# A graph polynomial filter on one NeuronCore: block 0 in three parts on two DMA queues, the masked last step on VectorE, 74-row transfers as 64 and 10, the order of the end

### What is the reference?

```python
def _laplacian(A):
    d = jnp.sum(A, axis=-1)
    dinv = 1.0 / jnp.sqrt(d)
    return A * dinv[:, None] * dinv[None, :]

def _poly(A, theta):
    t = jax.nn.sigmoid(theta)
    P = jnp.eye(N); seg = P
    for i in range(theta.shape[0]):
        seg = seg @ A
        P = P + seg * t[i]
    return P

S = _laplacian(_poly(_laplacian(adj), theta))
rank = jnp.argsort(jnp.argsort(-S, axis=-1), axis=-1)
S = S * jnp.where(rank < 4, 1.0, 0.0)        # the four largest of each row
y = (S @ x) @ W.T + b
out = layernorm(x + y, axis=-1)
```

### Which lines change?

- Block 0 of `adj` is loaded in two halves, the second now from ScalarE's DMA queue. ScalarE copies and sums columns 0 to 676 and 677 to 1023; VectorE sums columns 1024 to 1353 straight from the raw block, and ScalarE copies them after the sigmoid. VectorE, no longer ScalarE, makes the high part of tile 1's first left block, from the reciprocal and the gate; ScalarE, no longer GpSimd, makes the gated diagonal `t0_diag`; GpSimd, no longer VectorE, makes the first half of block 0's low part. Three warm-up products go.
- The masked step Y of tiles 0 and 1 is made by VectorE in three operations, behind the last block, no longer by GpSimd in four.
- The load of the last 74 rows of `adj` for the dot products is two transfers, of 64 and of 10 rows, and so is the last store (the 10 rows from ScalarE's queue).
- The last tile's chunks begin with columns 842 to 1353, so the diagonal falls in the first chunk, not the second. The addition of the final product stands ahead of the last gathered row's, not behind it.

```diff
@@ -37,18 +37,20 @@
 
     FINAL = 3
     CUT = FINAL * 128
-    LAST_CHUNKS = [(CUT, BANK), (CUT + BANK, N - CUT - BANK), (0, CUT)]
+    LAST_CHUNKS = [(N - BANK, BANK), (CUT, N - CUT - BANK), (0, CUT)]
     RING = 4
     LOADS = K + T + T - RING
     QS = 4
     GS = 3
     HALF = N // 2
+    THIRD = 2 * BANK
+    EVEN = 64
     Y_SPLIT = T // 2
     XW = N - 128 * Y_SPLIT
     PICKED = 768
     FIRST = 256 + 128 + 4
     HEAD = 6
-    WARM = 14
+    WARM = 11
 
     def rows(t):
         return 128 if t < T - 1 else LAST
...
 
+        def arrivals(n):
+
+            s = ring_slot(n)
+            split = n >= K + T - 1 and s == ring_slot(K + T - 1)
+            return 16 * sum(ring_slot(j) == s for j in range(1, n + 1)) + (16 if split else 0)
+
         def loads_of(k):
...
                     sp.wait_ge(lo_full, n - RING + 1)
+                    if n == RING:
+                        sp.wait_ge(first_lo, 1)
                 if n >= K:
                     k = n - K if n < K + T else LOADS - 1 - n
                     src = adj[k * 128:k * 128 + rows(k), :]
@@ -202,7 +214,11 @@
                 else:
                     src = adj[n * 128:(n + 1) * 128, :]
                 s = ring_slot(n)
-                sp.dma_start(a_ring[0:src.shape[0], s, :], src).then_inc(a_in[s], 16)
+                if n == K + T - 1:
+                    sp.dma_start(a_ring[0:EVEN, s, :], src[0:EVEN, :]).then_inc(a_in[s], 16)
+                    sp.dma_start(a_ring[EVEN:LAST, s, :], src[EVEN:LAST, :]).then_inc(a_in[s], 16)
+                else:
+                    sp.dma_start(a_ring[0:src.shape[0], s, :], src).then_inc(a_in[s], 16)
 
...
                 if k == Y:
                     sp.wait_ge(y_ready, 1)
                 elif k:
-                    sp.wait_ge(pair_hi, k + 1)
+                    sp.wait_ge(pair_hi, k)
                     if k < KW:
                         sp.wait_ge(pair_lo, k + 1)
                 sp.dma_start(pair_raw[:, k, 0, :], adj_t[2, :, k, :]).then_inc(third_in[k], 16)
...
 
             sp.dma_start(a_ring[:, 0, 0:HALF], adj[0:128, 0:HALF]).then_inc(half_in[0], 16)
-            sp.dma_start(a_ring[:, 0, HALF:N], adj[0:128, HALF:N]).then_inc(half_in[1], 16)
             sp.dma_start(keep[:, PICKED - 256:PICKED - 256 + FIRST], first).then_inc(first_in, 16)
...
             sp.dma_start(out[0:(T - 1) * 128, :].rearrange("(t p) c -> p t c", p=128),
                          h[:, 0:T - 1, :]).then_inc(stored, 16)
             sp.wait_ge(normed, T)
-            sp.dma_start(out[(T - 1) * 128:N, :], h[0:LAST, T - 1, :]).then_inc(stored, 16)
-            sp.wait_ge(stored, 32)
+            sp.dma_start(out[(T - 1) * 128:(T - 1) * 128 + EVEN, :], h[0:EVEN, T - 1, :]).then_inc(stored, 16)
+            sp.wait_ge(stored, 48)
...
                                      scale=b_scale[:, k:k + 1]).then_inc(pair_hi, 1)
 
+            act.dma_start(a_ring[:, 0, HALF:N], adj[0:128, HALF:N]).then_inc(half_in[1], 16)
             act.wait_ge(cleared, 1)
             nc.scalar.activation(unread_gate[:, :], to_rows[:, 0:2], ACT.Sigmoid)
-            for i in range(2):
-                half = slice(i * HALF, i * HALF + HALF)
+            for i, part in enumerate((slice(0, HALF), slice(HALF, THIRD))):
                 act.wait_ge(half_in[i], 16)
-                nc.scalar.activation(b_hi[:, 0, half], a_ring[:, 0, half], ACT.Copy,
-                                     accum_out=half_sum[:, i:i + 1]).then_inc(half_ready, 1)
+                nc.scalar.activation(b_hi[:, 0, part], a_ring[:, 0, part], ACT.Copy,
+                                     accum_out=part_sum[:, i:i + 1]).then_inc(part_ready, 1)
             act.wait_ge(first_in, 16)
             nc.scalar.activation(t_gate[:, :], th_sb, ACT.Sigmoid).then_inc(gate_ready, 1)
-            pair_high(0)
+            nc.scalar.activation(b_hi[:, 0, THIRD:N], a_ring[:, 0, THIRD:N], ACT.Copy).then_inc(part_ready, 1)
+            act.wait_ge(gate_ready, 1)
+            nc.scalar.activation(t0_diag[:, :], ident, ACT.Copy, scale=t_gate[:, 0:1]).then_inc(t0_ready, 1)
             for k in range(1, K):
...
             nc.scalar.activation(final_t, final_t_ps, ACT.Copy).then_inc(final_in, 1)
             deviation(T - 1, T)
+            act.wait_ge(normed, T)
+            act.dma_start(out[(T - 1) * 128 + EVEN:N, :], h[EVEN:LAST, T - 1, :]).then_inc(stored, 16)
...
                 nc.tensor.matmul(ps[:, 2 * SET:2 * SET + BANK], warm[:, 0:128], warm[:, 128:128 + BANK],
                                  start=True, stop=True)
-            pe.wait_ge(pair_hi, 1)
-            pe.wait_ge(half_ready, 2)
-            product(1, 0, at_hi, b_hi, start=True)
+            pe.wait_ge(first_hi, 1)
+            pe.wait_ge(part_ready, 2)
+            product(1, 0, at_hi, b_hi, CHUNKS[0:2], start=True)
+            pe.wait_ge(part_ready, 3)
+            product(1, 0, at_hi, b_hi, CHUNKS[2:3], start=True)
             pe.wait_ge(diag_hi, 1)
             product(0, 0, at_hi, b_hi, start=True)
             pe.wait_ge(pair_lo, 1)
             for m in range(2):
                 product(m, 0, at_lo, b_hi)
+            pe.wait_ge(first_lo, 1)
             pe.wait_ge(lo_full, 1)
             product(0, 0, at_hi, b_lo).then_inc(steps_done, 1)
             product(1, 0, at_hi, b_lo)
...
 
-            def scale_of(k):
-
+            def inverse_of(k):
                 nc.vector.reciprocal(rinv_k[:, k:k + 1], rowsum[:, k:k + 1]).then_inc(rinv_ready, 1)
                 dve.wait_ge(rinv_ready, k + 1)
-                if k == 0:
-                    dve.wait_ge(gate_ready, 1)
+
+            def scale_of(k):
                 nc.vector.tensor_tensor(b_scale[:, k:k + 1], rinv_k[:, k:k + 1], t_gate[:, 1:2],
                                         ALU.mult).then_inc(scale_ready, 1)
 
...
 
-            dve.wait_ge(half_ready, 1)
-            nc.vector.tensor_tensor(b_lo[:, 0, 0:HALF], a_ring[:, 0, 0:HALF], b_hi[:, 0, 0:HALF].bitcast(f32),
-                                    ALU.subtract)
-            dve.wait_ge(half_ready, 2)
-            nc.vector.tensor_tensor(rowsum[:, 0:1], half_sum[:, 0:1], half_sum[:, 1:2], ALU.add).then_inc(first_sum, 1)
+            dve.wait_ge(half_in[1], 16)
+            nc.vector.tensor_reduce(part_sum[:, 2:3], a_ring[:, 0, THIRD:N], AX.X, ALU.add).then_inc(part_summed, 1)
+            dve.wait_ge(part_summed, 1)
+            dve.wait_ge(part_ready, 2)
+            nc.vector.tensor_reduce(rowsum[:, 0:1], part_sum[:, :], AX.X, ALU.add).then_inc(first_sum, 1)
             dve.wait_ge(first_sum, 1)
+            inverse_of(0)
+            dve.wait_ge(gate_ready, 1)
+            nc.vector.tensor_scalar(at_hi[:, 1, 0, :], first_pair[:, 1, :], rinv_k[:, 0:1], t_gate[:, 1:2],
+                                    ALU.mult, ALU.mult).then_inc(first_hi, 1)
             scale_of(0)
             dve.wait_ge(scale_ready, 1)
             dve.wait_ge(t0_ready, 1)
             diagonal_half(0, first_pair)
+            dve.wait_ge(first_hi, 1)
             pair_low(0, first_pair, slice(1, 2)).then_inc(pair_lo, 1)
+            dve.wait_ge(part_ready, 3)
             nc.vector.tensor_tensor(b_lo[:, 0, HALF:N], a_ring[:, 0, HALF:N], b_hi[:, 0, HALF:N].bitcast(f32),
                                     ALU.subtract).then_inc(lo_full, 1)
             for k in range(1, K):
                 dve.wait_ge(hi_full, k)
+                inverse_of(k)
                 scale_of(k)
...
                                           ).then_inc(y_copied, 1)
 
+            y_raw, y_half = pair_raw[:, Y, :, :], at_hi[:, :, Y, :]
+            dve.wait_ge(pair_hi, Y)
+            nc.vector.tensor_scalar(y_raw, y_raw, b_scale[:, Y:K], tail_mask[:, 1:2], ALU.mult, ALU.mult
+                                    ).then_inc(y_masked, 1)
+            nc.vector.tensor_scalar(y_half, y_half.bitcast(f32), tail_mask[:, 0:1], None, ALU.mult).then_inc(y_masked, 1)
+            dve.wait_ge(y_masked, 2)
+            nc.vector.tensor_tensor(y_half, y_half.bitcast(f32), y_raw, ALU.add).then_inc(y_ready, 1)
+
             nc.vector.tensor_copy(degree[:, :], rowsum[:, 0:T]).then_inc(degree_ready, 1)
...
                     s = ring_slot(n)
-                    dve.wait_ge(a_in[s], 16 * sum(ring_slot(j) == s for j in range(1, n + 1)))
+                    dve.wait_ge(a_in[s], arrivals(n))
                     if k or i:
...
                 nc.vector.scalar_tensor_tensor(s, ps[0:p, n * BANK:n * BANK + cw], d[0:p, m:m + 1],
                                                row_vec[0:p, c:c + cw], ALU.mult, ALU.mult).then_inc(scaled, 1)
-                if n == 1:
+                if n == 0:
                     add_diagonal(m, T + n)
                 else:
...
                     if j:
                         dve.wait_ge(mixed, TOP * m + j)
+                    if m == T - 1 and j == TOP - 1:
+                        dve.wait_ge(final_done, 1)
+                        nc.vector.scalar_tensor_tensor(h[0:p, m, :], final_ps, e[0:p, m:m + 1], h[0:p, m, :],
```

(56 more changed lines are left out.)

### What did one profiled run look like?

How to read it: one execution, slowest core, us unless ns; L and a number is a source line. 1 busy time by engine, 2 the same in 40 slices (tenths; PEclk the granted TensorE clock), 3 DMA queues, 4 the chain that set the end, 5 groups by cost and what they waited for, 6 DMA issues and landing times. The chain is left out here.

```text
span 243.6 us, 3079 instructions
## 1 busy us (share of the span) xinstructions
PE 228.5 (94%) x1104; PEld 189.0 (78%) x1104; DVE 161.9 (66%) x289; ACT 79.2 (33%) x165; POOL 150.2 (62%) x156
## 2 busy tenths in 40 slices
PE   7799999589999999998999999999999999999961
PEld 2588888478888888886888888888888888866741
DVE  2699985206994308798097089779879925719884
ACT  5566845020900094202049109009008004020010
POOL 0029999980892049893017788788878878540560
PEclk9999999979999999999999999999999999999995
DMA  6999999326997134880460410410400010010130
GB/s 194 405 333 361 351 280 393 136 98 212 296 344 247 65 120 142 314 322 21 135 254 0 145 27 1 145 27 0 145 22 5 13 24 5 0 22 3 22 68 12
DMA packets 13578, 34.78 MB, mean 143 GB/s; under 512 B 3929, under 2 KB 7174, under 8 KB 13568
## 3 DMA queue, kind: packets, MB, share of 16 engines
q1 hardware_dynamic: 11760, 32.24, 37.7%
q0 software_dynamic: 1808, 2.42, 4.5%
HBM read 33.70 MB, written 0.96 MB: 142 GB/s over the span
## 5 line engine op out<-in xcount | busy, mean ns | idle before, releaser
L436 PE MATMUL ps<-b_hi,at_hi 128*128 128x512 f32 (+3 forms) x324 | 85.0, 368 | 1.2 <-ACT q L339 1.2
L436 PE MATMUL ps<-b_lo,at_hi 128*128 128x512 f32 (+4 forms) x270 | 73.5, 368 | 0.0
L436 PE MATMUL ps<-b_hi,at_lo 128*128 128x512 f32 (+4 forms) x270 | 73.4, 368 | 0.0
L436 PEld LDWEIGHTS ps<-b_hi,at_hi 128*128 128x128 f32 (+1 forms) x324 | 56.0, 184 | 12.2 <-ACT q L339 1.5
L587 DVE SCALAR_TENSOR_TENSOR keep<-a_ring,row_vec 128x1354 bf16<-128x1354 f32 (+1 forms) x22 | 38.9, 1766 | 29.4 <-DMA row_vec<-vec_dram 19.1
L807 POOL DMA_INDIRECT keep<-y_dram,top_at x40 | 43.0, 1074 | 22.1 <-DVE top_at L634 11.0
L436 PEld LDWEIGHTS ps<-b_lo,at_hi 128*128 128x128 f32 (+1 forms) x270 | 46.7, 184 | 8.8
L436 PEld LDWEIGHTS ps<-b_hi,at_lo 128*128 128x128 f32 (+1 forms) x270 | 46.8, 184 | 8.8
L318 ACT ACTIVATE at_raw<-at_raw,b_scale 128x128 f32<-128x128 f32 x87 | 26.3, 389 | 35.5 <-DMA at_raw<-in_adj_t 35.5
L698 DVE SCALAR_TENSOR_TENSOR h<-keep,coef,h 128x64 f32<-128x64 f32 (+1 forms) x44 | 16.0, 364 | 27.0 <-DMA keep<-y_dram,top_at 24.9
L780 POOL TENSOR_SCALAR at_raw<-at_raw,b_scale 128x128 f32<-128x128 f32 x9 | 7.9, 877 | 29.3 <-DMA at_raw<-in_adj_t 29.1
(11 more groups left out here) (116 smaller groups left out, 209.7 us busy)
## 6 DMA issues: line engine op xcount, KB each, us to landing
a_ring<-in_adj SPq DMA_DIRECT2D x26, 677.0 KB, 6.2
at_raw<-in_adj_t SPq DMA_DIRECT2D x8, 768.0 KB, 5.9
row_vec<-vec_dram SPq DMA_DIRECT2D x3, 677.0 KB, 4.0
at_raw<-in_pairs SPq DMA_DIRECT2D x11, 128.0 KB, 6.6
a_ring<-in_adj_tail SPq DMA_DIRECT2D x2, 677.0 KB, 9.1
at_raw<-in_adj_t SPq DMA_DIRECT2D x12, 64.0 KB, 6.3
a_ring<-in_adj SPq DMA_DIRECT2D x2, 338.5 KB, 3.2
keep<-y_dram,top_at POOLq DMA_INDIRECT x40, 2.4
```

What stands on the lines that cost most here:

```text
L436: mm = nc.tensor.matmul(ps[0:w, base + c:base + c + cw], left[:, b, k, 0:w], right[:, k, c:c + cw], start=(k == 0 and n == 0), stop=(k == ...
```

### How fast was the old version?

| quantity | us |
|---|---|
| median of 3 executions | 245.66 (245.08 to 248.49) |
| profiled execution: time; span | 245.64; 243.6 |
| TensorE busy; granted clock, mean | 228.5 (94%); 0.98 of full |
| VectorE, GpSimd, ScalarE busy | 161.9, 150.2, 79.2 |
| TensorE, warm-up products (14) | start 1.25, busy 5.20 |
| first real product; wait before it, on ScalarE's `at_hi` | 8.12; 1.7 |
| TensorE's wait on GpSimd's `at_hi` (L749) | 3.8 |
| TensorE's wait on ScalarE's evacuation (L339) | 1.2 |
| VectorE: last low part of the blocks (L499) | 39.00, for 1.57 |
| VectorE: row vector's arrival ends the idle time before `dots(0)` | 56.96 |
| last gather, four issues on GpSimd | 232.47 to 237.16 |
| store of the last 74 rows, issue | 241.59 |

### What did the forecast say?

TensorE was taken to bound the kernel until 234.6 us, before a short tail. Savings of 5.5 (masked step), 1.2 (second stop), 0.2 (start), 0.6 and perhaps 0.1 us (tail) summed to 7.6: 238.1 us, range 236.3 to 240.2.

### Did it help?

The kernel now needs 3.1% less time.

The changed kernel takes 237.18 us (median of 4 executions, 237.01 to 238.57), the kernel before 245.37 us in the same comparison: a ratio of 0.9689, with a 95% interval of 0.9636 to 0.9741. The profiled span falls from 243.6 to 235.5 us.

A forecast was written before the change was run, and what follows sets the result against it.

The forecast's parts named there:

- the masked step: Masked last step of tiles 0 and 1: moving it to VectorE ends TensorE's 4.14 us idle and slow restart; 5.5 us off.
- The second stop: TensorE's wait on tile 3's evacuation: the split 74-row load and earlier spread bring its chain some 12 us forward; 1.2 us off.
- the strongest way to the other side: If the 74-row load lands no earlier and VectorE's new work delays dot products, tile 3's evacuation returns the gain: near 246.6 us.
- The start: Before the first product: the second queue may bring the gate's data slightly earlier; 0 to 0.4 us, 0.2 taken.
- The tail: End of the run: diagonal and final addition leave the gather's path, 0.6 us; split store perhaps 0.1 us.
- The diagonal's 0.3 us: Last tile: the diagonal, 0.29 us and its gap, leaves the gather's path.
- The addition of the final product: End of the run: the final addition, 0.28 us and its gap, leaves the gather's path.
- The split store: Last store in two transfers: saves perhaps 0.1 us.
- The shorter warm-up: Before the first block: a longer pause after fewer warm-up products could lower the clock, costing 1 to 2 us.
- the two large terms: The 5.5 us taken off for the masked step and the 1.2 us for tile 3's evacuation.
- the small ones: The start's 0.2 us and the tail's 0.6 us, with perhaps 0.1 us for the split store.

### Why was the prediction right, and where its steps missed?

**The main cause.** In the changed kernel TensorE works without a break from its first real product to the last tile; what shortened the run is the end of two of its stops, 7.0 of the 8.1 us in the traces. The larger was at the masked last step of tiles 0 and 1. GpSimd made it in four operations that ended at 49.6 us, TensorE's weight loads stood idle for 4.14 us, and those after it were slow for a while (granted clock 0.50 from 51 to 53 us), which cost another 1.4 us. On VectorE the same work ends at 41.45 us, and TensorE passes without a gap: 5.58 us less up to tile 2. With only this step put back on GpSimd, the changed kernel took 243.21 us against 237.18, with a 4.2 us wait and the slow loads again. With the whole old start put back instead, it kept its gain, at 237.53 us. The prediction took off 5.5 us for the masked step; that step held.

**The second stop.** TensorE waited 1.2 us for the evacuation of tile 3 (ScalarE's copy of the finished tile, which frees its place for the next), which in ScalarE's program stands behind a square root that needs VectorE's dot products with all rows of the matrix. The prediction said that the split load of the last 74 rows, and the degree vector spread over all partitions earlier, bring this chain forward by some 12 us, and that the wait goes. The root moved from 114.20 to 102.52 us, the wait is gone, and this stretch gained 1.43 us for the 1.2 forecast (TensorE's weight loads had stood idle for 1.51 us). Of the load itself: with one transfer for the 74 rows VectorE waits 7 us for them, while the DMA engines are 15% busy and move 58 GB/s; with 64 and 10 rows there is no wait. The Trainium skill, in "DMA: Bandwidth & Descriptors", section "Why a DMA increments its semaphore by 16 and not by 1", says that such a transfer runs on the largest number of DMA engines up to 16 that divides its rows, which makes 2 for 74 rows, 16 for 64 and 10 for 10. The trace agrees: two engines of sixteen would be 12.5%, as an estimate, beside the 15% seen.

**The two cannot be added up one by one.** The prediction named as the strongest way to the other side that tile 3's evacuation takes the gain back. With the masked step alone moved, that happened in part: the kernel took 241.26 us where 245.18 was measured for the kernel before, TensorE's wait on the evacuation grew from 1.2 to 2.1 us, and the loads behind it lost 1.4 us to a lower clock. With the 74-row load whole in the otherwise changed kernel the wait was 3.0 us, the clock loss 1.4 us again, and the time 241.06 us. So putting back the masked step costs 6.0 us and putting back the whole load 3.9 us, together more than the 8.2 us of the change: the split load is worth most when the masked step no longer holds TensorE back. The prediction priced it at 1.2 us, and that was the wait seen next to the old masked step's stop.

**The start: the term was too small for the traces, and the gate's data no longer set the first product.** The prediction took 0.2 us, for gate data (the transfer that brings theta for ScalarE's sigmoid) that might come a little earlier by the second queue. They did, landing at 4.9 to 5.2 us in the four profiles with two queues and at 5.2 to 7.1 in the four with one. But with two queues the first half of block 0 came later, and the first product followed it, 2.7 us after ScalarE's first copy each time. The first product came 0.85 us earlier than in the profiled execution of the kernel before, and that is mostly the landing of one transfer there: the gate's took 5.5 us in it, and 3.6 in another profile with the same start. Under two queues the first product came at 7.0 to 7.3 us, under one, old and new start together, at 6.6 to 8.1. With both halves of block 0 back on one queue the time was 237.06 us, and with the whole old start back 237.53, beside 237.18. What the new start is worth by itself stays open: by the medians it is a third of a microsecond, but the ratio to the kernel before is lower with the old start, 0.9653 beside 0.9689, and neither difference is clear of the noise.

**The tail: one step held, one failed, one had the wrong sign.** The diagonal's 0.3 us (VectorE's addition of the diagonal to the last tile's second chunk, now done with the first) left the path to the gather, as forecast: the last gathers start 0.33 us sooner after the second chunk. The addition of the final product did not leave the path behind the gather, though the prediction credited about 0.3 us. The code puts the addition ahead of the last row's, but inside the same turn of the loop, behind the wait for that row; the prediction read the order of the additions and not that of the wait. With the wait moved behind the addition, the addition started 0.3 us sooner after the third row's, and the last one ended 0.2 us sooner. The split store was to save perhaps 0.1 us and cost 0.17: its issue takes 0.52 us on SyncE instead of 0.27, and from there the span ends after 2.18 us instead of 2.01. The other profiles agree: 2.0 us with the one store, 2.1 to 2.2 in five with the two.

**The shorter warm-up did no harm.** The pause between the warm-up and the first product was 1.68 us, against 1.67 before, and the first weight loads ran at the same speed, 0.53 us for three against 0.54.

The sum, 7.6 us, came near the 8.1 us of the traces because the two large terms were nearly right (6.7 us forecast, 7.0 in the traces). That the small ones nearly cancelled, 0.65 us too little at the start and about 0.5 us too much in the tail, was luck, and the more so as the start's part differs from execution to execution.

### What carries over to other kernels?

Price a stop of the bounding engine with the slow restart that may follow it, and ask which chain sets the next stop: a gain upstream is kept only as far as that chain moves too. Two parts that feed the same stop should be tried together as well as alone, since their worth alone does not add up. When an operation is moved ahead of another to leave a path, look where its wait stands, and before a start is compared in two traces, look at several to see how much a transfer's landing varies.

### What did the runs show of the hardware?

In the profiled executions a short wait cost TensorE nothing beyond itself and a longer one did. Behind 1.2 us of waiting (kernel before) its loads ran at full speed at once, three in 0.53 us. Behind waits of 2.1 us (masked step alone moved), 3.0 (74-row load whole) and 3.8 (kernel before) it lost 1.4 us within the next eighteen loads, and behind 4.2 (masked step back) 1.9. The granted clock was 0.50 to 0.52 there for two microseconds (112 to 114 us in the first two, 51 to 53 in the others). The loads of 1.03 us beside 0.57 are those of the lower of its two levels, 1.2 GHz beside 2.4. Other executions may have paid less: with the masked step alone moved, one of ten took 238.92 us at a mean granted clock of 0.989, the rest 240.81 to 244.03 at 0.975 to 0.983.

VectorE's `tensor_scalar` for the first left block took 0.80 us in the changed kernel and ended as GpSimd's subtraction beside it did. VectorE and GpSimd in the changed kernel's timeline:

```profile
5.53 1.61 POOL L848 TENSOR_TENSOR b_lo<-a_ring,b_hi 128x677 fp32r<-128x677 f32 x1 [5.09 <-ACT b_hi L308]
...
6.42 0.80 DVE L546 TENSOR_SCALAR at_hi<-keep,rinv_k,t_gate 128x128 fp32r<-128x128 f32 x1
```

GpSimd ends at 7.14 us and VectorE at 7.22. With both halves on one queue GpSimd's operation ran from 4.84 to 6.46 us and VectorE's from 6.00 to 6.55, 0.55 us. In all five profiles in which these two operations run beside each other, VectorE's ended 0.08 to 0.09 us behind GpSimd's, whatever its start. The Trainium skill, in "GPSIMD Engine Reference", section "Specifications", says that GpSimd shares its memory interfaces with VectorE and contends with some forms of VectorE's instructions; the trace is in keeping with it, but whether VectorE's instruction has such a form here no run shows. Moving GpSimd's subtraction away from this spot was not tried, so the cause is argued and not shown.

Two queues did not make the start's transfers faster: the first half of block 0 was taken up at 4.28 to 4.59 us in the four profiles with two queues, and at 3.76 to 3.91 in the four with one.
